# Cross-attention and expert FFN: where VectorE forms the low part of a chunk's down weights

### What does this kernel compute?

```python
x = x + xattn(_layernorm(x), ctx_1024, ...)
x = x + ffn(_layernorm(x), gate_weight, gate_up_proj, down_proj, layer_alpha)
...
def expert_step(acc, xs):
    w_gu, w_d, c_e = xs
    gu = x @ w_gu.T
    g, u = jnp.split(gu, 2, axis=-1)
    h = jax.nn.silu(g) * u
    acc = acc + h @ w_d.T * c_e[:, None]
    return (acc, None)
```

### What was edited?

In the first group, VectorE's subtraction for the down weights of chunk j+1 moves from the end of slot 0 of chunk j, ahead of that chunk's `gated`, to slot 1, right behind `gated` and ahead of slot 1's steps and of `shared_up`. The subtraction itself and all that the other engines do stay the same.

```diff
                             if i == 0:
                                 early_stored()
                             gated(i)
+                            if u == 0 and split_in_ring(j + 1):
+                                ring_low_down(j + 1)
                         if s == 2:
                             shared_up(i)
...
                         for step, *arg in ahead.get(k, ()) if u + 2 < GROUPS else ():
                             step(u + 2, *arg)
-                        if s == 0 and u == 0 and split_in_ring(j + 1):
-                            ring_low_down(j + 1)
```

### Where does the old version spend its time?

How to read it: one execution, slowest core, us unless ns; L and a number is a source line. 1 busy time by engine, 2 the same in 40 slices (tenths; PEclk the granted TensorE clock), 3 DMA queues, 4 the chain that set the end, 5 groups by cost and what they waited for, 6 DMA issues and landing times.

```text
span 580.6 us, 10102 instructions
## 1 busy us (share of the span) xinstructions
PE 541.6 (93%) x3648; PEld 446.2 (77%) x3648; DVE 384.7 (66%) x751; ACT 223.8 (39%) x398; POOL 315.5 (54%) x246
## 2 busy tenths in 40 slices
PE   7867997998997999999999999999999999999996
PEld 6866875876785877878887887878887788888885
DVE  6897677899778777789547568489356644342334
ACT  3583344464443433534423333533423233322231
POOL 3077013579766654558554454549445466566652
PEclk9988998999999999999999999999999999999999
DMA  8379627577775879998656657798656759879871
GB/s 297 121 239 330 231 46 215 156 231 259 243 244 192 275 245 241 244 258 246 216 151 214 184 166 243 210 251 252 189 181 204 216 186 298 259 241 299 258 220 36
DMA packets 84385, 127.56 MB, mean 220 GB/s; under 512 B 7504, under 2 KB 42480, under 8 KB 84336
## 3 DMA queue, kind: packets, MB, share of 16 engines
q1 hardware_dynamic: 81744, 123.77, 69.4%
q10 hardware_dynamic: 2592, 3.15, 1.6%
HBM read 103.56 MB, written 23.33 MB: 219 GB/s over the span
## 4 chain that ended last, share of the span: by engine, by line
PE 70%; DVE 23%; issue 4%; ACT 2%; DMA 1%; DVEq 0%
PE FF L1181 19%; PE FF L1183 18%; PE FF L1182 18%; DVE prob L911 2%; PE AT L1344 2%; PE AT L1326 2%; PE AT L1237 2%; DVE hid L1025 2%; DVE prob L888 2%; PE AT L1301 1%; PE AT L1181 1%; DVE nw L733 1%; PE AT L1183 1%; DVE st L744 1%; PE AT L1182 1%
## 5 line engine op out<-in xcount | busy, mean ns | idle before, releaser
L411 POOL TENSOR_TENSOR h_lo<-hid,h_hi 128x512 fp32r<-128x512 f32 x95 | 123.5, 1300 | 136.3 <-ACT h_hi L610 136.1
L407 POOL TENSOR_TENSOR hid<-t_gate,hid 128x512 f32<-128x512 f32 x95 | 125.2, 1318 | 90.9 <-DVE hid L1025 90.9
L1181 PE MATMUL FF<-x_hi,up_w 128*128 128x512 f32 x384 | 155.3, 404 | 13.1 <-DVE t_gate L1009 8.8
L1009 DVE SCALAR_TENSOR_TENSOR t_gate<-t_gate,FF 128x512 f32<-128x512 f32 x96 | 65.6, 684 | 135.5 <-ACT t_gate L598 135.4
L1183 PE MATMUL FF<-x_hi,up_w 128*128 128x512 f32 x384 | 150.3, 391 | 0.0
L1182 PE MATMUL FF<-x_lo,up_w 128*128 128x512 f32 x384 | 150.2, 391 | 0.0
L598 ACT ACTIVATE t_gate<-FF 128x512 f32<-128x512 f32 x96 | 57.4, 598 | 227.2 <-PE FF L1183 227.1
L1181 PEld LDWEIGHTS FF<-x_hi,up_w 128*128 128x128 f32 x384 | 72.4, 189 | 34.0 <-issue 10.8
L1183 PEld LDWEIGHTS FF<-x_hi,up_w 128*128 128x128 f32 x384 | 72.3, 188 | 15.6
L1182 PEld LDWEIGHTS FF<-x_lo,up_w 128*128 128x128 f32 x384 | 72.5, 189 | 13.1
L1181 PE MATMUL FF<-h_hi,dn_w 128*128 128x512 f32 x192 | 76.8, 400 | 0.3 <-DVE h_lo L1166 0.3
(11 more groups left out here) (182 smaller groups left out, 737.7 us busy)
## 6 DMA issues: line engine op xcount, KB each, us to landing
up_w<-w_dram SPq DMA_DIRECT2D x79, 512.0 KB, 4.8
dn_w<-w_dram SPq DMA_DIRECT2D x79, 256.0 KB, 4.7
cb<-c_dram SPq DMA_DIRECT2D x63, 192.0 KB, 4.0
w_dram<-up_w SPq DMA_DIRECT2D x17, 512.0 KB, 3.9
wr<-w_ffn SPq DMA_DIRECT2D x21, 384.0 KB, 5.0
cb<-c_dram SPq DMA_DIRECT2D x62, 128.0 KB
w_dram<-ws SPq DMA_DIRECT2D x7, 768.0 KB, 8.3
w_dram<-dn_w SPq DMA_DIRECT2D x17, 256.0 KB, 4.0
```

The costliest lines, as they stand in the source:

```text
L407: G.tensor_tensor(hid[i % 2][:], t_gate[i % 2][:], hid[i % 2][:], ALU.mult).then_inc(sem["h"], 1)
L411: G.tensor_tensor(h_lo[i % 3][:], hid[i % 2][:], h_hi[i % 3][:].bitcast(F32), ALU.subtract)\
L1009: V.scalar_tensor_tensor(t_gate[i % 2][:], t_gate[i % 2][:], 1.0, G_BANK, ALU.add, ALU.mult)\
L1181: T.matmul(dst, left[0], right[0], start=first, stop=False)
```

### What were the times without the change?

| what | before |
|---|---|
| median of the timed runs | 582.68 us |
| profiled execution: its time, span | 582.58 us, 580.6 us |
| TensorE matmuls busy | 541.6 us (93%) |
| VectorE busy | 384.7 us (66%) |
| stretch 115 to 135 us: VectorE, TensorE, GpSimd busy of 20 us | 19.09, 18.69, 15.53 |
| stretch 135 to 155 us: VectorE, TensorE, GpSimd busy of 20 us | 18.89, 17.80, 17.97 |
| stretch 155 to 175 us: VectorE, TensorE, GpSimd busy of 20 us | 13.63, 19.84, 14.22 |
| stretch 470 to 580 us: VectorE, TensorE busy of 110 us | 39.98, 106.01 |

### Faster or slower?

The kernel now needs 0.96% more time.

| what | before | after |
|---|---|---|
| median of the timed runs | 582.46 us (580.06 to 582.68, 6 runs) | 587.38 us (585.03 to 588.68, 6 runs) |
| ratio after / before, 95% interval | | 1.0096 (1.0071 to 1.0121) |
| profiled execution: time, span | 582.58, 580.6 us | 586.93, 585.0 us |
| the 17 splits, added over their rows | 14.3 us | 18.4 us |
| stretch 112 to 215 us: TensorE, GpSimd busy of 103 us | 94.45, 74.86 | 92.57, 70.07 |

The change made the kernel about 5 us slower.

What follows compares the result with a forecast made beforehand. VectorE was taken to pace the first group for a while from 115 us, TensorE the time behind that stretch. Gains of 1.0 and 1.5 less 1.3 us gave 1.2 us, so 581.5 us, 579.0 to 584.2 in 8 of 10 cases.

Steps and rivals of the forecast that it cites:

- just ahead of the shared product is often a quiet moment for GpSimd: First group's saturated stretch: the split placed there runs while GpSimd is idle, saving 0.3 us on each of five splits, 1.5 us.
- 3.0 us come off the chain ahead of gated tiles, of which a third, 1.0 us, is kept.: First group: three splits of 0.80, 0.81 and 1.42 us leave the chain; the next wait takes most back, 1.0 us gained.
- The shared product on the chain at 165 and 200 us costs 0.5 to 0.8 us each.: At 164.9 and 199.9 us the old place filled a pause, the new one doesn't: 1.3 us lost together.
- The rival: Split takes 0.80 us or more ahead of the shared product; TensorE waits for it and the up weights: 584.0 us.
- Behind this stretch TensorE sets the pace, so what is won reaches the end.: After the first group's stretch, TensorE paces the kernel, so the 1.2 us gain should reach the end.

### Why was the prediction wrong?

The forecast was 581.5 us, 1.2 us faster, with a range to 584.2; measured were 587.4 us, 4.9 us slower and outside. The main cause: in its new place the split, a VectorE subtraction with all operands in SBUF, starts 0.04 to 0.12 us behind a 1.3 us GpSimd subtraction (the low part of the hidden tile) on eight of 17 chunks and ends only 0.28 us after that one's end, so its median rose from 0.80 to 1.45 us. With that GpSimd subtraction held until the split was through, and the split left in its new place, the split's median was 0.42 us and the kernel took 580.2 us. About 2 us of these 7.2 come in the old place too, where the same wait took the kernel to 580.4 us; the rest, 5.2 us, is about the loss of the move.

- **The step that failed: "just ahead of the shared product is often a quiet moment for GpSimd", counted as 1.5 us gained.** The evidence was that GpSimd waits 15.0 us in total for the shared product. GpSimd is idle right before the shared product, but the split doesn't run there. It runs right behind the gated tile, and what starts GpSimd's subtraction, in six of the eight cases, is ScalarE's copy right behind the tanh that starts the gated tile: one engine releases both. The 17 splits came to 18.4 us instead of 14.3, +4.1 us where I had -1.5. That the meeting costs more than the work is shown by the split of 32 of 256 columns: an eighth of the work still took 1.30 us on such a chunk, and the kernel 584.0 us, against 587.4 with the whole split and 578.5 with none.
- **"3.0 us come off the chain ahead of gated tiles, of which a third, 1.0 us, is kept."** TensorE's wait for gated tiles did fall, from 4.9 to 2.1 us between 100 and 200 us. Nothing was kept: its wait for the shared product rose from 0.7 to 2.9 us and that of the weight loads from 1.0 to 4.6 us. This term was too large, but its error of 1.0 us is a small part of the miss. With GpSimd's subtraction held behind the split, old and new place took 580.4 and 580.2 us, so no gain of the exchange shows there either, though in the old place six splits still took over 1.1 us behind other GpSimd instructions and in the new one two.
- **"The shared product on the chain at 165 and 200 us costs 0.5 to 0.8 us each."** The mechanism was right, the size wrong. From gated tile to shared product those two chunks took 2.13 and 2.29 us before and 3.58 and 3.74 us after, 1.45 us more each, again by splits of 1.5 us behind GpSimd's subtraction. And the term counted too few chunks: in the kernel before the chain also passes through the shared product at 132.8, 139.9 and 177.4 us. On the three chunks from 121 to 133 us that step went from 1.3 us to 2.7, 2.7 and 2.9 us.
- **The rival** (the split holds back the shared product, 584.0 us) named the direction and the tile, but priced the split at its old median of 0.80 us. It also expected TensorE to wait more for the up weights' low part; that wait fell from 3.2 to 1.0 us.
- **"Behind this stretch TensorE sets the pace, so what is won reaches the end."** This held for a loss: the gated tiles of chunks 30 to 95 all start 4.4 us later than before.
- The clock is not the main cause. The profiled execution after shows it at half from about 181 to 184 us, behind a 2.1 us pause of TensorE; between 180 and 185 us the granted clock is 0.66, which is 1.7 us of full speed lost (an estimate). But four of the six timed runs have a mean clock of 0.991 to 0.994, no lower than the kernel before (0.985 to 0.993 in 29 runs), and took 585.0 to 587.9 us.

What stays open: how the 4.5 us share out over the chunks. The gated tile is 3.1 us late at chunk 10, 1.8 at 14, 3.0 at 20 and 5.0 at 21, so part of each loss is made up again. The splits' sum rose by 4.1 us, but not all splits are on the chain, and other VectorE instructions in SBUF also moved against GpSimd's; one in the router near 208 us took 1.10 us instead of 0.19.

### What carries over to other kernels?

An instruction's time in the profile belongs to the place where it ran. Before moving a VectorE instruction whose inputs are all in SBUF, lay the timelines of GpSimd and VectorE over each other at the new place and ask which event starts the GpSimd instruction there; if one engine releases both, they can meet again and again, here on eight of 17 chunks, and VectorE's, which starts up to 0.12 us late, pays GpSimd's whole length. If GpSimd has slack, let it wait for the short VectorE instruction: here that took the kernel from 587.4 to 580.2 us, and in the old place still from 582.4 to 580.4 us.

### What did the runs show of the hardware?

- A VectorE subtraction of 128x256 takes 0.41 us alone. When it starts 0.04 to 0.12 us behind a GpSimd subtraction, it takes 1.45 to 1.54 us and ends 0.28 us after that one's end. One of 128x32 takes 0.18 us alone and then 1.22 to 1.31, ending 0.05 us after. The wait lies inside the recorded duration of the VectorE instruction; no idle time shows it.
- A VectorE instruction with a single tensor input in SBUF can be held too: a row normalisation of 128x256 took 0.40 us, and 1.37 to 1.39 us when it started 0.1 us behind a GpSimd instruction.
- The gated tile and the shared product, each with one input in PSUM, aren't held in this way: they take 0.63 to 0.69 us and 0.68 to 0.69 us on all 96 chunks, over GpSimd's work or not.
- The granted clock fell to half behind a TensorE pause of 1.88 us with the split right behind the shared product, behind one of the same 1.88 us with the split of 32 columns, and behind one of 2.07 us in the kernel after. It did not fall behind one of 1.88 us in the kernel without the splits, nor behind one of 2.40 us in the kernel before. So the length of that pause alone doesn't tell; what does wasn't tried.
